# Layer 0's normalisation: sums beside y on VectorE, squares on ScalarE

## The chip, the cores and the metric

The kernel runs on all 8 cores of one Trainium2 chip. Each core works on two of the 16 graphs, and no core needs another one's result. The metric is device time in microseconds of the slowest core: 320.96 us before, the median of 3 runs (320.57 to 321.19). A core has five engines with a queue of its own each, which work in the order of their programs and wait for one another by semaphores: TensorE (PE, with its weight loads as PEld), VectorE (DVE), ScalarE (ACT), GpSimd (POOL) and SyncE (SP), which issues transfers.

## The reference

Four layers over graphs of N = 1024 nodes with D = 256 features. Each adds a graph layer to `x` and normalises the sum over the features:

```python
x = _layernorm(x + _L0_gnn_ref(x, adj, ...))   # then layers 1, 2, 3

def _layernorm(x, axis=-1, eps=1e-5):
    m = jnp.mean(x, axis=axis, keepdims=True)
    v = jnp.var(x, axis=axis, keepdims=True)
    return (x - m) / jnp.sqrt(v + eps)

def _L0_gnn_ref(x, adj, theta, W_h, W_t, b_t):
    norm = ((jnp.sum(jnp.abs(adj), axis=-1) + 1e-06) ** (-0.5))[..., None]
    f_hom = jnp.einsum('bnd,de->bne', x, theta) * norm
    f_hom = jnp.einsum('bnm,bmd->bnd', adj, f_hom) * norm
    f_het = jnp.einsum('bnd,de->bne', x, W_h)
    gate = jax.nn.sigmoid(jnp.einsum('bnd,de->bne', x, W_t) + b_t)
    return jax.nn.elu(gate * f_hom + (1.0 - gate) * f_het)
```

Layer 2 is like layer 0. Layer 1 multiplies three times in a chain by the adjacency, each row divided by its sum, and adds the four terms with weights. Layer 3 multiplies by a weight and by the adjacency.

## The kernel before

A graph is kept as T = 8 tiles of 128 nodes, 256 features wide. Two tiles make a pair u (0 to 3), in which the normalisation works. The work is a list of eight steps, places 0 to 7: layer 0 for slot 0 and slot 1 (the core's two graphs), then layer 1 for both, layer 2, layer 3. Each engine has one program over these steps, and the order in it is written out by hand: a call that stands at "tile t" of a loop is queued behind everything of earlier tiles.

In a step, `x` is turned by TensorE (line 451) into banks of PSUM; ScalarE copies the turned tile as a high part `xt_hi` (line 685, `turned`), and VectorE takes the low part `xt_lo` (line 971, also `turned`). TensorE multiplies both by the weights (`through_weights`, lines 494 and 508). ScalarE copies the product as `f_hi` (line 810, `high_part`) and VectorE makes its remainder `f_lo` (line 1015). Then TensorE multiplies by the adjacency (line 561, `product`), tile by tile, into three banks; the first two or three tiles of a step are begun together. In the same loop, behind the product of tiles 3 to 6, it turns the pairs of the next step (line 568). The third and fourth of these turns wait for VectorE's `xt_lo` of the pair two before (line 446), as the two turn banks are used in rotation.

In layer 0 VectorE reads a product into `mixed` (line 1050), adds the gated `side` per pair (line 1054), and calls `residual`: `y = max(mixed, 0) + x` (line 1079), `y = (expo - 1) + y` (line 1083) for the pair, with `expo` the exponential that ScalarE makes (lines 776 and 778, `exponential`), then the statistics of each tile (lines 1097 and 1098) and their mean and variance (line 1102). GpSimd turns these into a factor and a shift per node (`inverse_deviation`, lines 1229 to 1238: add, multiply by -1, power, multiply), and ScalarE applies them (line 785, `normalise`), which writes `x`. The pairs 0 and 1 of a step are treated within its own product, the pairs 2 and 3 in the next step.

Around the change, at places 1 and 2: on ScalarE, `normalise(before, 2)` and `normalise(before, 3)` of slot 0 stand at tiles 1 and 4 of slot 1's product, `turned` for layer 1 at tiles 3 to 6, `exponential` at 3, 5 and 7, `normalise(step, 0)` at 7. On VectorE, `residual(before, 2)` and `(before, 3)` stand at tiles 0 and 2, `turned` at 3 to 6, `residual(step, 0)` and `(step, 1)` at 3 and 5. At place 2, layer 1's first product, the links of the chain on VectorE make `f_lo` (line 1015) and add to `side` (line 1029), and ScalarE makes `f_hi` from the product (line 873). In layer 0 VectorE and ScalarE also go over the rows of the adjacency as they arrive (`mask`, line 932, and `degrees`, line 714), and a tile of rows is asked for when both have done with the one whose buffer it takes (line 390).

Of the kernel before, what the change touches and what calls it, by code (L numbers as in the profile page):

```python
# [14 lines left out]
ALU = mybir.AluOpType  # L15
ACT = mybir.ActivationFunctionType
# [116 lines left out]
def gnn_stack(nc, x, adj_rows, adj_t, weights, small, out):  # L133
# [9 lines left out]
    with ExitStack() as ctx:  # L143
# [43 lines left out]
        mean_var = sb("mean_var", [P, T, 2])  # L187
        rstd = sb("rstd", [P, T])
# [91 lines left out]
        dve_stats = signal("dve_stats", every(PAIRS))  # L280
        dve_mean = signal("dve_mean", every(PAIRS))
# [399 lines left out]
        def _(act):  # L681
# [98 lines left out]

            def normalise(step, u):

                for t in (2 * u, 2 * u + 1) if (step.place, u) != (len(ORDER) - 1, PAIRS - 1) else (2 * u,):
                    act.wait_ge(pool_shift.sem, pool_shift.at(step, u + 1))
                    last = nc.scalar.activation(xs[step.slot][:, t, :], y_buffer(step, u)[:, t % 2, :], ACT.Identity,  # L785
                                                scale=rstd[:, t:t + 1], bias=shift[:, t:t + 1])
                last.then_inc(act_x.sem, 1)
# [37 lines left out]
            for step in FRONT:  # L825
# [30 lines left out]
                if before is not None and not step.gated:  # L856
                    normalise(before, 1)
                    if step.layer == LAST:
                        normalise(before, 2)
                for stage in range(step.last_stage + 1):  # L860
                    for t in range(T):
                        for tile in looked_at(step, True, t):
                            degrees(*tile)
                        if step.place == 1 and t in (1, 4):
                            normalise(before, 2 + t // 4)
                        if before is not None and not step.gated and stage == 0:
# [9 lines left out]
                        else:  # L876
# [7 lines left out]
                            if step.gated and t in (3, 5, 7):  # L884
                                exponential(step, t // 2 - 1)
                    if step.place == 0:

                        act.wait_ge(load_second, 16)
                        split_weights(range(FIRST, EARLY))
# [32 lines left out]
        def _(dve):  # L922
# [135 lines left out]
            def statistics_free(step, u):  # L1058
                if u:
                    dve.wait_ge(dve_mean.sem, dve_mean.at(step, u))  # L1060
                elif step.before():
# [9 lines left out]
            def residual(step, u):  # L1071
# [4 lines left out]
                if step.gated:  # L1076
# [5 lines left out]
                    dve.wait_ge(act_exp.sem, act_exp.at(step, u + 1))  # L1082
                    nc.vector.scalar_tensor_tensor(to, expo[:, u % 2], -1.0, to, ALU.add,  # L1083
# [103 lines left out]
        def _(pool):  # L1187
# [39 lines left out]
            def inverse_deviation(step, u):  # L1227
                pool.wait_ge(dve_mean.sem, dve_mean.at(step, u + 1))
# [147 lines left out]
```

## Time and profile before

| | |
|---|---|
| median of 3 runs | 320.96 us |
| the profiled execution's own time | 320.19 us |
| its span on the slowest core | 318.3 us |
| PE busy | 293.1 us (92%) |
| DVE busy | 215.7 us (68%) |
| ACT busy | 168.2 us (53%) |
| POOL busy | 123.4 us (39%) |
| transfers | about 300 GB/s until 72 us, little after |

The span is from the first to the last instruction of the slowest core, and the profiled execution's own time is 1.9 us longer. The shares are means over stages with different limits. So a wait is looked up in its stage: who stood still there, and for whom. Times in the rows are microseconds from the start of the span; "idle before" names what the engine waited for.

### The profile page before, as it was taken

The page shows a single profiled execution, that of the slowest core. Times are in us where ns is not written, and L with a number is a line of the kernel's source. Part 1 is how long each engine was busy: PE and PEld are TensorE (multiplying, and loading weights), DVE is VectorE, ACT ScalarE, POOL GpSimd, SP SyncE. Part 2 cuts the span into 40 slices and gives each one's busy share as a digit, 9 for nine tenths or more (in the row PEclk, how much of TensorE's full clock was granted, in tenths as well). Part 3 has the DMA queues.
Part 4 walks back from the last instruction along what each step waited for, and adds up shares of the span by engine and source line. Part 5 has one row for each costly group of instructions (what it writes and reads, how often), then busy time and mean ns, then how long its engine had stood idle before and what let it go on. Part 6 is the DMA issues. An engine that isn't in the chain of part 4 may idle for free.

```text
span 318.3 us, 5768 instructions; the slowest of 8 cores (315.5 to 318.3 us)
## 1 busy us (share of the span) xinstructions
PE 293.1 (92%) x2116; PEld 274.9 (86%) x2116; DVE 215.7 (68%) x473; ACT 168.2 (53%) x359; POOL 123.4 (39%) x214
## 2 busy tenths in 40 slices
PE   2699898979989899999999999999999999989990
PEld 1588797868979899999999999989998998878990
DVE  0679289768997775368764437684797569964463
ACT  2679759787666342124532202497269873643332
POOL 0243627226648500015840001435133423866633
PEclk9999999999999999999999999999999999999996
DMA  7999999981000000000000000000000000000032
GB/s 154 279 349 321 307 309 332 309 275 63 2 1 2 0 2 0 2 0 2 1 2 0 2 0 2 0 2 2 2 0 3 0 0 3 0 0 2 16 151 100
DMA packets 6845, 23.85 MB, mean 75 GB/s; under 512 B 672, under 2 KB 1056, under 8 KB 6560
## 3 DMA queue, kind: packets, MB, share of 16 engines
q1 hardware_dynamic: 4608, 15.08, 15.4%
q0 software_dynamic: 2208, 8.39, 8.6%
q8 instruction: 18, 0.29, 0.4%
q14 instruction: 11, 0.09, 0.1%
HBM read 21.37 MB, written 2.10 MB: 74 GB/s over the span
## 4 chain that ended last, share of the span: by engine, by line
PE 56%; DVE 17%; DMA 12%; issue 5%; POOL 4%; ACT 3%; SPq 1%; DVEq 0%; POOLq 0%; ACTq 0%
PE product_ps L561 33%; DMA stage_adj<-in_adj_rows 8%; PE x_ps L494 6%; PE product_ps L611 6%; DMA adj<-in_adj_t 4%; DVE y L1083 2%; PE product_ps L494 2%; DVE mixed L1050 2%; DVE y L1079 2%; PE logit_ps L508 2%; PE product_ps L508 2%; PE turn_ps L451 2%; DVE xt_lo L971 2%; PE x_ps L631 1%; DVE stats L1097 1%
## 5 line engine op out<-in xcount | busy, mean ns | idle before, releaser
L561 PE MATMUL product_ps<-f_hi,adj 128*128 128x256 f32 x640 | 158.0, 287 | 3.0 <-DVE side L1029 1.1
L561 PE MATMUL product_ps<-f_lo,adj 128*128 128x256 f32 x640 | 155.1, 283 | 0.0
L561 PEld LDWEIGHTS product_ps<-f_hi,adj 128*128 128x128 f32 x640 | 122.6, 192 | 4.9 <-DVE side L1029 1.5
L561 PEld LDWEIGHTS product_ps<-f_lo,adj 128*128 128x128 f32 x640 | 122.8, 192 | 0.0
L1231 POOL TENSOR_SCALAR rstd<-mean_var 128x2 f32<-128x2 f32 x32 | 8.6, 268 | 129.8 <-DVE mean_var L1102 129.0
L785 ACT ACTIVATE x<-y,shift,rstd 128x256 f32<-128x256 f32 x63 | 34.4, 593 | 43.9 <-POOL shift L1237 43.9
L685 ACT ACTIVATE xt_hi<-turn_ps 128x512 fp32r<-128x512 f32 x24 | 14.0, 594 | 42.6 <-PE turn_ps L451 42.6
L1015 DVE SCALAR_TENSOR_TENSOR f_lo<-product_ps,norms,f_hi 128x256 fp32r<-128x256 f32 x40 | 19.2, 480 | 25.4 <-ACT f_hi L873 25.1
L873 ACT ACTIVATE f_hi<-product_ps,norms 128x256 fp32r<-128x256 f32 x32 | 14.5, 471 | 34.9 <-PE product_ps L561 34.9
L1029 DVE SCALAR_TENSOR_TENSOR side<-product_ps,norms,side 128x256 f32<-128x256 f32 x48 | 22.6, 475 | 9.7 <-PE product_ps L561 9.7
L494 PE MATMUL x_ps<-w_hi,xt_hi 128*128 128x512 f32 (+1 forms) x64 | 24.5, 383 | 4.0 <-DVE w_lo L1108 3.8
L611 PE MATMUL product_ps<-adj,f_hi 128*128 128x512 f32 (+1 forms) x80 | 26.6, 349 | 0.2 <-DVE f_lo L977 0.2
L611 PE MATMUL product_ps<-adj,f_lo 128*128 128x512 f32 (+1 forms) x80 | 26.5, 348 | 0.0
L1235 POOL TENSOR_TENSOR rstd<-rstd,minus_half 128x2 f32<-128x2 f32 x32 | 24.2, 756 | 2.7
L494 PE MATMUL x_ps<-w_lo,xt_hi 128*128 128x512 f32 (+1 forms) x64 | 24.2, 378 | 0.0
L494 PE MATMUL x_ps<-w_hi,xt_lo 128*128 128x512 f32 (+1 forms) x64 | 23.9, 374 | 0.0
L1050 DVE SCALAR_TENSOR_TENSOR mixed<-product_ps,norms,gate 128x256 f32<-128x256 f32 x32 | 14.8, 474 | 10.5 <-PE product_ps L561 10.5
L971 DVE TENSOR_TENSOR xt_lo<-turn_ps,xt_hi 128x512 fp32r<-128x512 f32 x24 | 16.3, 684 | 7.7 <-ACT xt_hi L685 7.7
L714 ACT ACTIVATE f_hi<-stage_adj 128x1024 fp32r<-128x1024 f32 x16 | 17.1, 1067 | 6.3 <-DMA stage_adj<-in_adj_rows 6.2
L1224 POOL TENSOR_TENSOR side<-side,stage_adj 128x512 f32<-128x512 f32 x12 | 16.0, 1339 | 10.2 <-ACT gate L767 10.2
L932 DVE SCALAR_TENSOR_TENSOR abs_adj<-stage_adj,abs_adj 128x1024 int32<-128x1024 int32 x14 | 17.1, 1218 | 4.2 <-DMA stage_adj<-in_adj_rows 4.0
L451 PE MATMUL turn_ps<-identity,x 128*128 128x128 f32 x96 | 15.0, 285 | 5.3 <-DMA x<-in_x 5.2
(126 smaller groups left out, 598.4 us busy)
## 6 DMA issues: line engine op xcount, KB each, us to landing
stage_adj<-in_adj_rows SPq DMA_DIRECT2D x16, 512.0 KB, 11.2
adj<-in_adj_t POOLq DMA_DIRECT2D x8, 512.0 KB, 10.0
adj<-in_adj_t POOLq DMA_DIRECT2D x2, 2048.0 KB, 18.3
x<-in_x SPq DMA_DIRECT2D x4, 512.0 KB, 7.6
stage_adj<-in_weights SPq DMA_DIRECT2D x1, 1024.0 KB, 6.4
out<-x SPq DMA_DIRECT2D x1, 1024.0 KB, 3.9
out<-x SPq DMA_DIRECT2D x3, 256.0 KB, 2.9
gate<-in_weights SPq DMA_DIRECT2D x1, 512.0 KB, 7.7
```

The source lines that it names most:

```text
L451: last = nc.tensor.transpose(turn_ps[u % 2][:, k, t * P:(t + 1) * P], xs[s][:, 2 * u + t, k * P:(k + 1) * P], identity[:, :])
L494: last = nc.tensor.matmul(x_bank(step, t)[:, 0:width * D], x_part[:, k, tile], w_part[:, k, first:first + width, :], start=n == 0, stop=n ...
L561: last = nc.tensor.matmul(product_bank(step, stage, t), block, f, start=(m == 0 and part is f_hi), stop=(m == T - 1 and part is f_lo))
L611: last = nc.tensor.matmul(unit_bank(step, i)[:, at:at + width], f, block, start=(m == 0 and part is f_hi), stop=(m == T - 1 and part is f_lo))
L714: nc.scalar.activation(unread, stage_adj[:, r, :].rearrange("p (t d) -> p t d", d=D), ACT.Abs, accum_out=sums[:, step.slot, 0, m:m + 1]).t ...
L785: last = nc.scalar.activation(xs[step.slot][:, t, :], y_buffer(step, u)[:, t % 2, :], ACT.Identity, scale=rstd[:, t:t + 1], bias=shift[:, ...
L932: nc.vector.scalar_tensor_tensor(odd_bits, tile, SIGN_OR_LOW_BITS, odd_bits, ALU.bitwise_and, ALU.bitwise_or).then_inc(dve_masked.sem, 1)
L971: nc.vector.tensor_tensor(xt_lo[:, :, at], turn_ps[u % 2][:, :, :], xt_hi[:, :, at].bitcast(F32), ALU.subtract).then_inc(dve_xt.sem, 1)
L1015: nc.vector.scalar_tensor_tensor(f_lo[:, b, t, :], source, scale, f_hi[:, b, t, :].bitcast(F32), ALU.mult, ALU.subtract).then_inc(dve_f.se ...
L1029: nc.vector.scalar_tensor_tensor(side[:, t, :], source, norms[:, s, CONV + stage + 1, t:t + 1], side[:, t, :], ALU.mult, ALU.add).then_inc ...
L1050: nc.vector.scalar_tensor_tensor(mixed[:, u % 2, t % 2, :], source, norm_of(step, t), gate[:, t, :], ALU.mult, ALU.mult).then_inc(dve_last ...
L1235: nc.gpsimd.tensor_tensor(at, at, minus_half[:, 0:2], ALU.pow).then_inc(pool_rstd.sem, 1)
```

## The change

In layer 0 alone, line 1083 becomes two instructions, one per tile, which also give the sum of `y` over the features. The statistics on VectorE (lines 1097, 1098 and 1102) are no longer run there. ScalarE gets a new function `spread`, which waits for these sums, makes minus the mean from them, and squares `y` minus the mean for each tile with the sum of the squares as a second output; the squares themselves are written over `expo`. GpSimd's `inverse_deviation` for layer 0 waits for ScalarE instead of VectorE and has three instructions instead of four. The calls of `spread` stand at written places in ScalarE's loops: for slot 0 at tiles 4 and 7 of its own product and 0 and 3 of slot 1's, for slot 1 at tiles 4 and 7 of its own, ahead of layer 1's first product and at its tile 3. The other layers are as before.

```diff
--- before.py
+++ after.py
@@ -185,6 +185,9 @@
         odd_graph = sb("odd_graph", [1, SLOTS], I32)
         stats = sb("stats", [P, 2, 6])
         mean_var = sb("mean_var", [P, T, 2])
+        y_sums = sb("y_sums", [P, T])
+        minus_mean = sb("minus_mean", [P, T])
+        squares = sb("squares", [P, T])
         rstd = sb("rstd", [P, T])
         shift = sb("shift", [P, T])
 
@@ -277,8 +280,10 @@
         dve_last = signal("dve_last", every(T))
         dve_act = signal("dve_act", {0: PAIRS, 1: PAIRS, 2: PAIRS})
         dve_y = signal("dve_y", {0: PAIRS, 1: PAIRS, 2: PAIRS})
-        dve_stats = signal("dve_stats", every(PAIRS))
-        dve_mean = signal("dve_mean", every(PAIRS))
+        dve_stats = signal("dve_stats", {1: PAIRS, 2: PAIRS, LAST: PAIRS})
+        dve_mean = signal("dve_mean", {1: PAIRS, 2: PAIRS, LAST: PAIRS})
+        act_minus_mean = signal("act_minus_mean", {0: PAIRS})
+        act_squares = signal("act_squares", {0: PAIRS})
 
         pool_shifted = signal("pool_shifted", {0: PAIRS})
         pool_norm = signal("pool_norm", {0: PAIRS})
@@ -776,6 +781,17 @@
                 nc.scalar.activation(expo[:, u % 2], mixed[:, u % 2], ACT.Relu, scale=-1.0).then_inc(act_relu.sem, 1)
                 act.wait_ge(act_relu.sem, act_relu.at(step, u + 1))
                 nc.scalar.activation(expo[:, u % 2], expo[:, u % 2], ACT.Exp, scale=-1.0).then_inc(act_exp.sem, 1)
+
+
+            def spread(step, u):
+                act.wait_ge(dve_y.sem, dve_y.at(step, u + 1))
+                nc.scalar.activation(minus_mean[:, 2 * u:2 * u + 2], y_sums[:, 2 * u:2 * u + 2], ACT.Copy,
+                                     scale=-1.0 / D).then_inc(act_minus_mean.sem, 1)
+                act.wait_ge(act_minus_mean.sem, act_minus_mean.at(step, u + 1))
+                for t in (2 * u, 2 * u + 1):
+                    last = nc.scalar.activation(expo[:, u % 2, t % 2, :], y_buffer(step, u)[:, t % 2, :], ACT.Square,
+                                                bias=minus_mean[:, t:t + 1], accum_out=squares[:, t:t + 1])
+                last.then_inc(act_squares.sem, 1)
 
 
             def normalise(step, u):
@@ -855,14 +871,24 @@
                     end_sums(step)
                 if before is not None and not step.gated:
                     normalise(before, 1)
+                    if before.layer == 0:
+                        spread(before, 2)
                     if step.layer == LAST:
                         normalise(before, 2)
                 for stage in range(step.last_stage + 1):
                     for t in range(T):
                         for tile in looked_at(step, True, t):
                             degrees(*tile)
+                        if step.place == 1 and t == 0:
+                            spread(before, 2)
+                        if step.place == 1 and t == 3:
+                            spread(before, 3)
+                        if step.layer == 0 and t == 4:
+                            spread(step, 0)
                         if step.place == 1 and t in (1, 4):
                             normalise(before, 2 + t // 4)
+                        if step.place == 2 and stage == 0 and t == 3:
+                            spread(before, 3)
                         if before is not None and not step.gated and stage == 0:
                             if step.layer == CHAIN and t in (2, 4):
                                 normalise(before, 1 + t // 2)
@@ -883,6 +909,8 @@
                                     turned(step.after(), t - 3)
                             if step.gated and t in (3, 5, 7):
                                 exponential(step, t // 2 - 1)
+                            if step.layer == 0 and t == 7:
+                                spread(step, 1)
                     if step.place == 0:
 
                         act.wait_ge(load_second, 16)
@@ -1058,7 +1086,7 @@
             def statistics_free(step, u):
                 if u:
                     dve.wait_ge(dve_mean.sem, dve_mean.at(step, u))
-                elif step.before():
+                elif step.before().layer:
                     dve.wait_ge(dve_mean.sem, dve_mean.at(step.before(), PAIRS))
 
 
@@ -1080,6 +1108,13 @@
                                                    ALU.add).then_inc(dve_act.sem, 1)
                     dve.wait_ge(dve_act.sem, dve_act.at(step, u + 1))
                     dve.wait_ge(act_exp.sem, act_exp.at(step, u + 1))
+                    if step.layer == 0:
+                        for t in (2 * u, 2 * u + 1):
+                            last = nc.vector.scalar_tensor_tensor(to[:, t % 2, :], expo[:, u % 2, t % 2, :], -1.0,
+                                                                  to[:, t % 2, :], ALU.add, ALU.add,
+                                                                  accum_out=y_sums[:, t:t + 1])
+                        last.then_inc(dve_y.sem, 1)
+                        return
                     nc.vector.scalar_tensor_tensor(to, expo[:, u % 2], -1.0, to, ALU.add,
                                                    ALU.add).then_inc(dve_y.sem, 1)
                 elif step.layer == CHAIN:
@@ -1225,6 +1260,18 @@
 
 
             def inverse_deviation(step, u):
+                if step.layer == 0:
+                    pool.wait_ge(act_squares.sem, act_squares.at(step, u + 1))
+                    pool.sem_inc(waits_apart, 1)
+                    at = rstd[:, 2 * u:2 * u + 2]
+                    nc.gpsimd.tensor_scalar(at, squares[:, 2 * u:2 * u + 2], 1.0 / D, LN_EPS, ALU.mult,
+                                            ALU.add).then_inc(pool_var.sem, 1)
+                    pool.wait_ge(pool_var.sem, pool_var.at(step, u + 1))
+                    nc.gpsimd.tensor_tensor(at, at, minus_half[:, 0:2], ALU.pow).then_inc(pool_rstd.sem, 1)
+                    pool.wait_ge(pool_rstd.sem, pool_rstd.at(step, u + 1))
+                    nc.gpsimd.tensor_tensor(shift[:, 2 * u:2 * u + 2], minus_mean[:, 2 * u:2 * u + 2], at,
+                                            ALU.mult).then_inc(pool_shift.sem, 1)
+                    return
                 pool.wait_ge(dve_mean.sem, dve_mean.at(step, u + 1))
                 pool.sem_inc(waits_apart, 1)
                 at = rstd[:, 2 * u:2 * u + 2]
```

## Rows read from the trace of the kernel before

**Rows 1.** Busy time by stretch: its length, then PE, PEld, DVE, ACT and POOL busy.
```profile
108.00:146.00 38.00, 37.85 (x317) 37.85 (x318) 22.57 (x51) 11.57 (x24) 2.31 (x7) 1.00 0.00 1
```

**Rows 2.** TensorE's waits: us in total, times, longest us.
```profile
PE product_ps L508 <- DVE mixed L1050: 1.4, 1, 1.4
...
PE product_ps L561 <- DVE side L1029: 1.1, 2, 0.8
...
PE product_ps L494 <- DVE mixed L1050: 0.8, 1, 0.8
```

**Rows 3.** Timeline of ScalarE, 36 to 72 us: start, duration, instruction, [idle before].
```profile
67.00 1.06 ACT L714 ACTIVATE f_hi<-stage_adj 128x1024 fp32r<-128x1024 f32 x1 [1.20 <-DMA stage_adj<-in_adj_rows]
```

**Rows 4.** Timeline of TensorE, 86 to 120 us.
```profile
87.86 0.63 PE L451 MATMUL turn_ps<-identity,x 128*128 128x128 f32 x4
...
93.36 0.38 PE L494 MATMUL product_ps<-w_hi,xt_hi 128*128 128x256 f32 x1 [0.81 <-DVE mixed L1050]
...
94.52 0.35 PE L494 MATMUL x_ps<-w_hi,xt_hi 128*128 128x256 f32 x1 [0.17 <-DVE f_lo L1015]
...
108.15 0.39 PE L561 MATMUL product_ps<-f_hi,adj 128*128 128x256 f32 x1 [0.81 <-DVE side L1029]
```

**Rows 5.** Timeline of VectorE, 72 to 114 us.
```profile
79.55 0.69 DVE L1079 SCALAR_TENSOR_TENSOR y<-mixed,x 128x512 f32<-128x512 f32 x1
...
80.27 0.69 DVE L1083 SCALAR_TENSOR_TENSOR y<-expo,y 128x512 f32<-128x512 f32 x1
...
82.06 0.85 DVE L1050 SCALAR_TENSOR_TENSOR mixed<-product_ps,norms,gate 128x256 f32<-128x256 f32 x2
...
87.04 0.68 DVE L971 TENSOR_TENSOR xt_lo<-turn_ps,xt_hi 128x512 fp32r<-128x512 f32 x1
```

**Rows 6.** VectorE's groups by line and shape: busy us, mean ns, idle before.
```profile
L932 DVE SCALAR_TENSOR_TENSOR abs_adj<-stage_adj,abs_adj 128x1024 int32<-128x1024 int32 x14 | 17.1, 1218 | 4.2 <-DMA stage_adj<-in_adj_rows 4.0
```

**Rows 7.** ScalarE's groups by line and shape.
```profile
L785 ACT ACTIVATE x<-y,shift,rstd 128x256 f32<-128x256 f32 x63 | 34.4, 593 | 43.9 <-POOL shift L1237 43.9
...
L761 ACT ACTIVATE gate<-gate 128x256 f32<-128x256 f32 x32 | 13.1, 426 | 0.1
...
L778 ACT ACTIVATE expo<-expo 128x512 f32<-128x512 f32 x16 | 10.1, 633 | 0.5
...
L714 ACT ACTIVATION_READ_ACCUMULATOR f_hi<-stage_adj 128x1 f32 x16 | 3.2, 198 | 0.0
```

**Rows 8.** Timeline of ScalarE, 72 to 114 us.
```profile
77.28 0.24 ACT L755 ACTIVATE sums<-sums 128x8 f32<-128x8 f32 x1
...
81.11 1.09 ACT L785 ACTIVATE x<-y,shift,rstd 128x256 f32<-128x256 f32 x2 [3.59 <-POOL shift L1237]
...
82.11 0.58 ACT L685 ACTIVATE xt_hi<-turn_ps 128x512 fp32r<-128x512 f32 x1
...
85.92 1.06 ACT L685 ACTIVATE xt_hi<-turn_ps 128x512 fp32r<-128x512 f32 x2
...
91.19 0.36 ACT L810 ACTIVATE f_hi<-x_ps 128x256 fp32r<-128x256 f32 x1
...
105.47 0.48 ACT L873 ACTIVATE f_hi<-product_ps,norms 128x256 fp32r<-128x256 f32 x1 [1.44 <-PE product_ps L561]
```

**Rows 9.** Timeline of GpSimd, 72 to 114 us.
```profile
78.78 0.22 POOL L1231 TENSOR_SCALAR rstd<-mean_var 128x2 f32<-128x2 f32 x1
...
80.88 0.20 POOL L1237 TENSOR_TENSOR shift<-shift,rstd 128x2 f32<-128x2 f32 x1
...
107.53 0.23 POOL L1231 TENSOR_SCALAR rstd<-mean_var 128x2 f32<-128x2 f32 x1 [0.74 <-DVE mean_var L1102]
...
108.92 0.19 POOL L1237 TENSOR_TENSOR shift<-shift,rstd 128x2 f32<-128x2 f32 x1
```

**Rows 10.** Timelines of VectorE and GpSimd, 103 to 107 us.
```profile
104.48 1.67 DVE L1083 SCALAR_TENSOR_TENSOR y<-expo,y 128x512 f32<-128x512 f32 x1
...
103.88 1.73 POOL L1255 TENSOR_TENSOR side<-f_hi,f_lo 128x512 f32<-128x512 f32 x1
```

## Prediction

> **What bounds the kernel now.** I read the waits of TensorE first: a change to VectorE, ScalarE and GpSimd can only pay where TensorE stops for them. It runs almost without a gap later: in the stretch from 108 to 146 us it is busy 37.85 of 38.00 us [rows 1]. So whatever TensorE's position is at 108 us, it carries to the end one to one. In and just after layer 0 its waits for VectorE are three [rows 2]: 1.4 us for `mixed` (line 1050) ahead of slot 1's logits, 0.8 us for the last `mixed` of slot 1 ahead of layer 1's weights, and 0.8 us for `side` (line 1029) in the first chain product.
>
> The first of the three is worth nothing. Behind it both engines wait for the last tiles of adjacency rows from memory: ScalarE idles 1.20 us ahead of the tile of 67.00 [rows 3], and the logits that TensorE needs next are queued behind the mask of that tile. I followed ScalarE by the same prices as below: it enters slot 1's weight loop some 2 us later, has used up the delay in its waits for four such tiles, of which this is the last, and starts it on time. The transfers don't move either, as that queue always holds another one. So I count from 72 us on, where slot 1's product and the end of slot 0's normalisation run side by side.
>
> What can be won there is read from the timeline of TensorE [rows 4]: 0.81 us ahead of 93.36, about 0.44 us between the end of that tile's six matmuls (0.72 us) and 94.52, and 0.81 us ahead of 108.15: 2.06 us.
>
> **What VectorE saves.** One `residual` is 2.51 us now, from 79.55 (line 1079) to the next `mixed` at 82.06 [rows 5]: 0.72 each for lines 1079 and 1083, the other 1.07 for two statistics, their wait and two aggregates. The change splits line 1083 in two halves of 128x256. Between line 932 (1024 columns, 1.218 us) and line 1083 (512 columns, 0.69 us) [rows 5, 6], 256 columns come to about 0.27 us, so a half takes 0.42 us. The next instruction starts about 0.08 earlier, at 0.34. What VectorE asks for an accumulator output no row shows. The bounds are nothing and, by the nearest row, ScalarE's reading of its accumulator (0.198 us [rows 7], half of it overlapped): I take 0.10 a half on the engine and 0.20 until it can be signalled. A `residual` then holds VectorE 0.72 + 2 x 0.44 = 1.6 us, 0.9 less, and `y` is there 0.72 + 0.44 + 0.62 = 1.78 us after its start.
>
> **What ScalarE gains.** `spread` is one Copy of 128x2 (0.24, as the 128x8 Copy of 77.28 [rows 8]) and two Squares with a pointer as bias. With constants such a tile takes 0.426 and with two pointers 0.593 [rows 7], so one pointer gives 0.51, 0.42 to the next start, plus 0.10 for reading the accumulator. With a wake-up of 0.03, as from 81.08 on GpSimd [rows 9] to 81.11 [rows 8], one `spread` holds ScalarE 0.03 + 0.24 + 2 x 0.52 = 1.3 us, or 1.1 if the reading hides wholly. It stands in ScalarE's one queue: what lies behind it waits for VectorE's `y` as well.
>
> **What GpSimd saves.** Its four small instructions took 2.30 us beside VectorE (78.78 to 81.08) and 1.58 alone (107.53 to 109.11) [rows 9]. One of about 0.29 goes: 1.3 to 2.0; I take 1.9 with the wake-up beside VectorE, 1.6 later.
>
> **The sum, in order of time.** ScalarE is free at 77.5 after the Copy of 77.28 [rows 8]. `spread(0,2)` to 78.8; GpSimd to about 80.9 (78.8 + 0.1 + 1.9, rounded); `normalise(0,2)` 80.9 to 81.9, where it was at 81.11 [rows 8]. The `y` of slot 0's last pair is ready by then, so `spread(0,3)` runs to 83.2, and only behind it comes `turned(2,0)`, to 83.8: it began at 82.11 [rows 8]. VectorE subtracts until 84.4, and the `residual` of slot 1's first pair has its `y` at 86.2. At the next tile the new order on ScalarE is `spread(1,0)`, `normalise(0,3)`, `turned(2,1)`: 86.2 + 1.3 + 1.0 + 0.6 = 89.1. Before, that activation ran at 85.92 without waiting for this `y` [rows 8]. VectorE has been idle since about 86.4; its subtraction runs from 89.1 instead of 87.04 [rows 5], and TensorE's turn of layer 1's last pair (line 446 waits for just this) moves from 87.86 [rows 4] by 2.1 us to 90.0. This is the step on which the forecast hangs: what VectorE has saved it spends waiting for ScalarE.
>
> From there TensorE has 4.7 us of work to where it stood at 92.55, now 94.65. VectorE needs 0.4 + 0.1 + 0.6 + 0.6 + 1.6 + 0.4 + 0.6 + 0.45 from 89.7: 94.45, so the old 0.81 us is gone, TensorE being 1.3 late at the fourth weight tile. ScalarE: 89.1 + 0.55 + 1.25 (`exponential`, two of 0.63 [rows 7]) + 0.55 + 1.0 (`normalise(1,0)`) + 1.25 + 1.3 (`spread(1,1)`) = 94.95, then `f_hi` of the first tile, which ran at 91.19 [rows 8], to 95.33, its remainder to 95.8: the fifth weight tile starts at 95.85 instead of 94.52, 1.3 late.
>
> In the first chain product the links of the first two tiles end at 104.85 instead of 103.55; the last `residual` of slot 1 takes 0.9 less than 3.7, so the third link ends at 108.5, just ahead of TensorE (107.34 + 1.3 = 108.65). The second 0.81 is won: 0.5 late. But `spread(1,3)` now stands ahead of `f_hi` of the fourth tile, which ran at 105.47 [rows 8]; it waits for `y` at about 107.7 and ends at 109.0, then GpSimd to 110.7, `normalise(1,3)` to 111.7, the fifth `f_hi` to 112.15, its remainder and link to 113.0, where the eighth tile of TensorE would start at 112.5. Another 0.5. Sum: +1.0 us. The profiled execution took 320.19 us, so it would be 321.2; it lies 0.77 under the median 320.96, and the same step from the median gives 322.0.
>
> **Two rules weighed.** Line 1083 took 1.67 us at 104.48, when GpSimd's line 1255 had started at 103.88 and itself took 1.73 [rows 10]: two instructions that each read two tiles held one another up. The Trainium skill, "SBUF — State Buffer", section "SBUF: two separate sides", has the two engines share one pair of ports, which one of them holds for a whole instruction; these rows agree. By that rule a split instruction could lose the ports in the middle.
>
> Full rate of one column in 1.04 ns is what lines 932 and 1083 show (0.53 us for 512 columns [rows 5, 6]), without an accumulator. The Trainium skill, "Vector Engine (DVE) Microarchitecture Reference", section "Points that are easy to get wrong", says that this instruction runs at half throughput with two sources that are not bf16, for want of a port for the accumulator; no row here has one.
>
> **The rivals.** (a) *Faster: VectorE's saving wins.* With the low ends (1.1 for a `spread`, GpSimd 1.3, no price for the sums on VectorE) the turn is at 88.3, 0.45 late; the fifth weight tile comes 0.4 early and the 0.81 at 108 goes too: -1.2, 319.8. It decides at the turn: less than about 1 us late there, and the 2.06 us pay for it. For it: VectorE is busy without a break from 78 to 101. Against: `y` to the turned pair is 1.3 + 1.0 + 0.6 on one queue even so. Chance 0.17.
> (b) *No difference beyond 0.2%* (0.64 us, about what a measurement of this kernel can tell from none): the middle of these prices, the turn 1.5 late, +0.3, 321.3. Chance 0.30.
> (c) *Slower by about twice the sum: the halves.* Either GpSimd gets in between two halves (one more of its instructions, 1.3 us, at three `residual`s in 79 to 108, of which about half reaches TensorE), or a half costs VectorE 0.27 more than the 0.42, so 0.69. The second adds 0.5 to the `y` of each of the two pairs on the chain. Both end at +2.0 to +2.4, 323.2. For it: the stretched rows of lines 1083 and 1255. Against: two halves stand back to back without a wait. With it goes the case that nothing is saved, an accumulator costing VectorE the 0.5 a half that the statistics cost. Chance 0.13 for all three.
>
> **How the numbers follow.** The forecast has 0.40, (c) 0.13, (b) 0.30, (a) 0.17. Slower by over 0.2% is 0.40 + 0.13 = 0.53, within 0.30, faster 0.17. The time is 322.0. The range leaves out the outer half of (a) and the outer part of (c): 320.2 to 323.4, from -0.8 to +2.4.
>
> **What would show it.** Right: ScalarE idle ahead of the Copy of `minus_mean` at slot 1's tile 4, the activation of `xt_hi` near 89 instead of 85.9, an idle VectorE ahead of line 971's second subtraction of 2 us, TensorE's wait for `xt_lo` ahead of its last turn, no wait for `mixed` near 94. Wrong: that turn within 1 us of 87.86 makes it (a); a half of 0.7 us or over 1 us beside GpSimd makes it (c). A later stretch than 114 us that changes by more than 0.3 us would show a step that I have missed.

## The result and the profile after

The changed kernel takes 322.32 us (median of 20 runs, 320.22 to 323.32), the kernel before 320.61 us on the same chip (median of 20). The ratio is 1.0049, with a 95% interval of 1.0035 to 1.0064: slower by 1.6 us. The forecast was 322.0. All ratios and their intervals are taken from executions in which no die of the chip is slowed by a lower clock, the medians from all, and on the chip of three of the experiments (two calls moved, three moved, the halves alone) cores 0 to 3 have a mean clock of about 0.98 in every execution, of the kernel before too. The engine shares moved as meant: VectorE has 5.2 us less to do than in the table of before, GpSimd 4.1 us less, ScalarE 8.8 us more. TensorE's busy time rose by 2.8 us with the same 2116 matmuls, and its clock row has a slice below 9 in the middle of the span. Part 1 and the clock row of part 2 of the page of after (span 320.6 us, the execution's own time 322.47):

```profile
PE 295.9 (92%) x2116; PEld 276.6 (86%) x2116; DVE 210.5 (66%) x465; ACT 177.0 (55%) x399; POOL 119.3 (37%) x206
...
PEclk9999999999979999999999999999999999999997
```

TensorE's waits of after (us in total, times, longest) answer to [rows 2]. The 0.8 for the last `mixed` ahead of layer 1's weights is gone; the last turn now waits 2.0 us for `xt_lo`; and in place of the 0.8 for `side` in the first chain product stands a wait of 0.4 there, two tiles later. The other wait for `side`, 0.25 us near 167 and 169 us, is the same in both kernels:

```profile
PE turn_ps L456 <- DVE xt_lo L999: 2.0, 1, 2.0
...
PE product_ps L566 <- DVE side L1057: 0.7, 2, 0.4
```

**A ruler.** The start of slot 1's product hangs on transfers, and lies between 69.4 and 73.6 us on the eight cores of one execution. So I measure each core from the matmul on the marks in that product (line 459 before, 464 after) to TensorE's first turn for layer 1's second slot, and call it M. TensorE's timeline of the kernel before, core 7, gives M = 137.05 - 73.05 = 64.00:

```profile
73.05 0.19 PE L459 MATMUL turn_ps<-marks,ones 128*1 128x1 f32 x2
...
107.07 0.28 PE L561 MATMUL product_ps<-f_lo,adj 128*128 128x256 f32 x1
...
137.05 0.60 PE L451 MATMUL turn_ps<-identity,x 128*128 128x128 f32 x4
```

All 8 cores of before have 64.00 to within 0.01. TensorE's timeline of after, core 6 (the slowest), answers to [rows 4], and gives M = 139.29 - 73.56 = 65.73:

```profile
73.56 0.19 PE L464 MATMUL turn_ps<-marks,ones 128*1 128x1 f32 x2
...
90.27 0.63 PE L456 MATMUL turn_ps<-identity,x 128*128 128x128 f32 x4 [1.96 <-DVE xt_lo L999]
...
90.86 0.28 PE L566 MATMUL product_ps<-f_lo,adj 128*128 128x256 f32 x1
90.97 0.29 PE L566 MATMUL product_ps<-f_hi,adj 128*128 128x256 f32 x1
...
92.19 0.41 PE L566 MATMUL product_ps<-f_lo,adj 128*128 128x256 f32 x1
92.41 0.42 PE L566 MATMUL product_ps<-f_hi,adj 128*128 128x256 f32 x1
...
94.74 0.28 PE L499 MATMUL x_ps<-w_hi,xt_lo 128*128 128x256 f32 x1
...
114.23 0.39 PE L566 MATMUL product_ps<-f_hi,adj 128*128 128x256 f32 x1 [0.40 <-DVE side L1057]
...
139.29 0.60 PE L456 MATMUL turn_ps<-identity,x 128*128 128x128 f32 x4
```

The eight cores fall into two groups. Cores 2, 3, 4 and 7 have M = 64.84 to 64.89, so +0.85. Cores 0, 1, 5 and 6 have 65.73 to 65.80, so +1.75. What parts them is in the rows above: matmuls that start 0.11 us apart at 90.9 are 0.22 apart at 92.3. The granted clock of that stretch, after, core 6 (from:to, length, PE, PEld, DVE, ACT and POOL busy, granted clock, DMA share, GB/s):

```profile
90.00:91.00 1.00, 0.73 (x7) 0.76 (x8) 0.96 (x3) 0.97 (x3) 0.00 (x0) 1.00 0.00 0
91.00:92.00 1.00, 1.00 (x9) 1.00 (x8) 1.00 (x3) 1.00 (x4) 0.00 (x0) 0.65 0.00 0
92.00:93.00 1.00, 1.00 (x6) 1.00 (x6) 0.96 (x4) 1.00 (x3) 0.00 (x0) 0.50 0.00 0
...
94.00:95.00 1.00, 1.00 (x8) 1.00 (x8) 0.96 (x3) 0.93 (x4) 0.00 (x0) 0.64 0.00 0
95.00:96.00 1.00, 1.00 (x11) 1.00 (x10) 0.79 (x2) 0.61 (x2) 0.80 (x2) 1.00 0.00 0
```

From just after the wait of 1.96 us the clock goes from 1.00 (2.4 GHz) to 0.50 (1.2 GHz) and is back by 95 us. From 88 to 98 us it is 0.83 on cores 0, 1, 5 and 6, and 1.00 on the others. In the kernel before it is 1.00 from 84 to 112 us on all eight. What the fall costs is read against core 3 of the same execution, whose clock stays (marks at 72.19):

```profile
91.87 0.28 PE L499 MATMUL x_ps<-w_hi,xt_lo 128*128 128x256 f32 x1
...
94.51 0.35 PE L499 MATMUL x_ps<-w_hi,xt_hi 128*128 128x256 f32 x1 [0.21 <-DVE f_lo L1043]
```

The same matmul of layer 1's weights starts 19.68 us behind the marks on core 3 and 21.18 on core 6 (94.74): 1.50 us are lost while the clock is low. Only 0.89 of it is left in M, because the rest falls into waits that core 3 has: the one ahead of the fifth weight tile (94.51) doesn't arise on core 6, which takes 0.43 off, and two short pauses behind it change by 0.18 in sum.

Now ScalarE of after, core 6, which answers to [rows 8]:

```profile
86.61 0.20 ACT L788 ACTIVATE minus_mean<-y_sums 128x2 f32<-128x2 f32 x1 [0.98 <-DVE y L1113]
...
87.84 1.08 ACT L801 ACTIVATE x<-y,shift,rstd 128x256 f32<-128x256 f32 x2
88.83 1.05 ACT L690 ACTIVATE xt_hi<-turn_ps 128x512 fp32r<-128x512 f32 x2
...
95.06 0.38 ACT L826 ACTIVATE f_hi<-x_ps 128x256 fp32r<-128x256 f32 x1
...
108.93 0.20 ACT L788 ACTIVATE minus_mean<-y_sums 128x2 f32<-128x2 f32 x1 [2.60 <-DVE y L1113]
```

This is the queue that the prediction named: `spread(1,0)` stands 0.98 us for VectorE's `y`, holds ScalarE 1.23 us (86.61 to 87.84), `normalise(0,3)` takes another 0.99, and only at 88.83 comes the high part that VectorE and TensorE wait for. VectorE's timeline shows the other half, with the halves of line 1083 (now 1113), and answers to [rows 5]:

```profile
80.06 0.69 DVE L1107 SCALAR_TENSOR_TENSOR y<-mixed,x 128x512 f32<-128x512 f32 x1
80.78 0.42 DVE L1113 SCALAR_TENSOR_TENSOR y<-expo,y 128x256 f32<-128x256 f32 x1
81.13 0.08 DVE L1113 DVE_READ_ACCUMULATOR y<-expo,y 128x1 f32 x1
81.13 0.42 DVE L1113 SCALAR_TENSOR_TENSOR y<-expo,y 128x256 f32<-128x256 f32 x1
...
81.47 0.87 DVE L1078 SCALAR_TENSOR_TENSOR mixed<-product_ps,norms,gate 128x256 f32<-128x256 f32 x2
...
89.43 0.69 DVE L999 TENSOR_TENSOR xt_lo<-turn_ps,xt_hi 128x512 fp32r<-128x512 f32 x1 [2.46 <-ACT xt_hi L690]
...
98.75 0.88 DVE L1113 SCALAR_TENSOR_TENSOR y<-expo,y 128x256 f32<-128x256 f32 x1
...
99.56 1.51 DVE L1113 SCALAR_TENSOR_TENSOR y<-expo,y 128x256 f32<-128x256 f32 x1
```

A `residual` is now 1.41 us (80.06 to 81.47) where it was 2.51, and what VectorE saves in this stretch it spends in an idle of 2.46 us for ScalarE.

### The profile page after: what moved, and what is told of

Same layout as the page of the kernel before. It is cut to its first block, busy times and chain, and to the rows that moved or that the text cites. A ratio compares the mean times of both kernels' runs of the same rounds, so it can differ in the third digit from the quotient of the medians.

```text
span 320.6 us, 5776 instructions; the slowest of 8 cores (315.5 to 320.6 us)
## 1 busy us (share of the span) xinstructions
PE 295.9 (92%) x2116; PEld 276.6 (86%) x2116; DVE 210.5 (66%) x465; ACT 177.0 (55%) x399; POOL 119.3 (37%) x206
## 4 chain that ended last, share of the span: by engine, by line
PE 55%; DMA 13%; DVE 12%; ACT 8%; POOL 5%; issue 4%; SPq 1%; POOLq 0%; DVEq 0%; ACTq 0%
PE product_ps L566 31%; DMA stage_adj<-in_adj_rows 8%; PE x_ps L499 7%; PE product_ps L616 6%; DMA adj<-in_adj_t 4%; PE product_ps L499 2%; ACT x L801 2%; PE turn_ps L456 2%; PE product_ps L513 2%; PE logit_ps L513 2%; ACT expo L792 2%; PE x_ps L636 1%; DVE y L1107 1%; DVE mixed L1078 1%; POOL adj L1225 1%
## 5 line engine op out<-in xcount | busy, mean ns | idle before, releaser
L1278 POOL TENSOR_SCALAR rstd<-mean_var 128x2 f32<-128x2 f32 x24 | 6.1, 253 | 120.2 <-DVE mean_var L1137 119.7
L1043 DVE SCALAR_TENSOR_TENSOR f_lo<-x_ps,norms,f_hi 128x256 fp32r<-128x256 f32 x24 | 11.6, 481 | 11.3 <-ACT f_hi L826 11.1
```

The source lines that it names most:

```text
L1043: nc.vector.scalar_tensor_tensor(f_lo[:, b, t, :], source, scale, f_hi[:, b, t, :].bitcast(F32), ALU.mult, ALU.subtract).then_inc(dve_f.se ...
```

## The experiments

Each is given with its edit against the kernel named; M is that of the eight cores of its profiled execution, and each time stands against the kernel before on the same chip.

### One order alone: the turn first

Against after, `spread(1,0)` goes behind `turned` of the third pair:

```diff
-                        if step.layer == 0 and t == 4:
+                        if step.place == 0 and t == 4:
                             spread(step, 0)
...
                                     turned(step.after(), t - 3)
+                            if step.place == 1 and t == 4:
+                                spread(step, 0)
```

> Measure M: from the matmul of the marks (near 73 us) to TensorE's first turn for layer 1's second slot. Before: 64.00 us on every core; after: 64.85 on four cores, 65.75 on the four whose granted clock fell behind the wait at the last turn. The edit moves spread(1,0) at slot 1's tile 4 behind normalise(0,3) and turned(2,1). Theory (ScalarE's queue makes the turn late): the wait of 1.96 us ahead of the last turn goes, no core loses its clock there, VectorE's last mixed of slot 1 ends 1.1 us earlier than before; but spread(1,1) still stands ahead of layer 1's first f_hi, so TensorE now waits near the fifth weight tile, 0.2 later than before: M 63.7 to 64.0. Rival (VectorE's halves or the mere load of ScalarE cost the time): the turn stays 1 us late or more, M 64.5 to 65.7.

320.56 us against 320.73, ratio 1.0014 (0.9991 to 1.0037). M is 63.96 to 64.01 on all cores: within 0.04 that of before, from one call moved by two places. The turn stands 14.73 us behind the marks without a wait (14.81 before, 16.71 after). No core's clock falls. ScalarE and VectorE, core 0:

```profile
86.58 0.57 ACT L690 ACTIVATE xt_hi<-turn_ps 128x512 fp32r<-128x512 f32 x1
87.06 0.19 ACT L788 ACTIVATE minus_mean<-y_sums 128x2 f32<-128x2 f32 x1
```
```profile
87.19 0.69 DVE L1001 TENSOR_TENSOR xt_lo<-turn_ps,xt_hi 128x512 fp32r<-128x512 f32 x1 [0.48 <-ACT xt_hi L690]
```

VectorE's idle of 2.46 is down to 0.48, so the whole loss of after hangs on this order. But nothing is won over before yet, and that the two are so nearly equal is chance: other waits make up this M, above all 1.43 us ahead of the fifth weight tile, behind `spread(1,1)`:

```profile
94.86 0.36 PE L499 MATMUL x_ps<-w_hi,xt_hi 128*128 128x256 f32 x1 [1.43 <-DVE f_lo L1045]
```

### Without `spread`

Against after, `spread` returns at once, and GpSimd's first instruction waits for `y` instead; the kernel leaves out the mean and the variance of layer 0, for which GpSimd takes constants:

```diff
             def spread(step, u):
-                act.wait_ge(dve_y.sem, dve_y.at(step, u + 1))
...
+                return
...
-                    pool.wait_ge(act_squares.sem, act_squares.at(step, u + 1))
+                    pool.wait_ge(dve_y.sem, dve_y.at(step, u + 1))
```

> Leaves out the variance of layer 0: spread does nothing, GpSimd takes its factor from constants as soon as y is there, in three instructions. So ScalarE has the load of before and VectorE that of after. Theory: VectorE's saving is real and was lost only to ScalarE; all three waits of 0.81, 0.44 and 0.81 go: M 61.9 to 62.3 against 64.00 before, the time 2 us under before. Rival (the halves cost VectorE what the statistics did, beside GpSimd or by the accumulator): M 63.5 or more.

318.20 us against 320.73, ratio 0.9928 (0.9904 to 0.9951). M is 61.10 to 61.12 on six cores, 2.9 below before (61.50 and 61.64 on cores 3 and 2, whose granted clock is 0.81 until about 75 us), and TensorE has no wait between the ends of the ruler. So where ScalarE does nothing for them, VectorE's and GpSimd's savings together are worth 2.9 us, and the eight calls of `spread`, as placed, cost 3.75 of TensorE's time (64.85 - 61.10) plus the clock.

### `spread` alone

Against before, the eight calls of `spread` at the places of after, with VectorE's statistics kept and the squares unused:

```diff
+            def spread(step, u):
+                act.wait_ge(dve_y.sem, dve_y.at(step, u + 1))
...
+                        if step.layer == 0 and t == 4:
+                            spread(step, 0)
...
+                            if step.layer == 0 and t == 7:
+                                spread(step, 1)
```

> The kernel before with the eight spreads added at the places that they have in the change, their results unused (the bias from a constant); VectorE and GpSimd as before. Theory: the load of ScalarE alone makes the turn 1.8 late, the fifth weight tile 1.7, and none of the waits for VectorE pays it back; with the wait at the chain's fourth f_hi M is 65.9 to 66.3, more where the clock falls. Rival (ScalarE has room for it, the change's loss is VectorE's): M within 0.5 of 64.00.

323.67 us against 320.73, ratio 1.0105 (1.0078 to 1.0133). M is 65.76 to 65.81, 0.1 under the expectation; the turn waits 1.85 us and the old waits of 0.8 for `mixed` and `side` are there again. So with `spread` at these places what VectorE and GpSimd save brings 0.94 (65.79 to 64.85), a third of what it brings without. The two parts don't add: -2.90 and +1.79 would give -1.1, and after has +0.85. That fits ScalarE's queue: VectorE's `y` comes earlier by its saving, but `spread`, `normalise` and the high part stand behind it one after the other, and VectorE waits for the last of them. On cores 1, 2, 4 and 6 the clock fell behind the wait of 1.85; their M is no longer, as the whole 1.5 us that the low clock costs falls into two waits that the others have: that of 0.8 for `mixed` and the one of 0.17 behind it, which by the gaps between starts are worth 1.07 and 0.41.

### TensorE's last turn one tile later

Against after, on TensorE alone:

```diff
-                        if stage == step.last_stage and 3 <= t < 3 + PAIRS and after.layer != LAST:
-                            turn(after, t - 3)
+                        if stage == step.last_stage and after.layer != LAST:
+                            last_turn = 7 if step.place == 1 else 6
+                            if 3 <= t < 6 or t == last_turn:
+                                turn(after, min(t, 6) - 3)
```

> The change as it is, but in slot 1 TensorE issues the last turn for layer 1 behind the product of tile 7 instead of ahead of it, so that the wait of 1.96 us is filled with that product. Theory: the end is set by ScalarE's and VectorE's chain (last subtraction, residual, last mixed, spread(1,1), first f_hi), which doesn't move, so TensorE waits 1.8 us a little later, at the fourth and fifth weight tile, and M is 64.8 on the cores whose clock stays and up to 0.9 more where it falls. Rival (the wait ahead of the turn is itself the loss): M 63 or less, and no clock falls.

322.13 us against 320.73, ratio 1.0046 (1.0028 to 1.0064). M is 64.82 to 64.85 on six cores: that of after. The turn has no wait, but 1.65 us stand ahead of the fourth weight tile, for `mixed`, and the fifth starts 22.32 us behind the marks, as in after. So TensorE's order isn't what costs: ScalarE and VectorE are late, whichever matmul has to meet it. On the other two cores, 5 and 7, the clock fell behind that wait, and M is 65.94 to 65.96: of the same 1.5 us that the low clock costs, 1.1 stay in M here.

### The other calls of `spread` moved too

Against the turn first, `spread(1,1)` goes behind layer 1's fourth `f_hi` (the next `exponential`, which writes the same buffer as its squares, waits for it):

```diff
                     high_part(step, t)
+                    if step.place == 2 and t == 3:
+                        spread(before, 1)
...
+                            if step.place == 2:
+                                act.wait_ge(act_squares.sem, act_squares.at(before, 2))
+                                act.sem_inc(waits_apart, 1)
                             exponential(before, PAIRS - 1)
...
-                            if step.layer == 0 and t == 7:
+                            if step.place == 0 and t == 7:
                                 spread(step, 1)
```

> As e1, and spread(1,1) no longer stands at tile 7 of slot 1's product but behind the fourth f_hi of layer 1. Theory (what stands ahead in ScalarE's queue): the wait of 1.43 us at the fifth weight tile falls to 0.1 or so, that tile starts at 20.3 us behind the marks instead of 21.5, and M is 62.7 (e1: 64.0; no spread at all: 61.1). Rival (ScalarE's load, wherever it stands): later f_hi or GpSimd's first terms, which queue behind its wait for these squares, come as much later, and M stays at 63.5 or more.

And on top of it, `spread(1,3)` one tile later and `normalise(1,3)` two:

```diff
-                        if step.place == 2 and stage == 0 and t == 3:
+                        if step.place == 2 and stage == 0 and t == 4:
                             spread(before, 3)
...
-                            if step.layer == CHAIN and t in (2, 4):
+                            if step.layer == CHAIN and t in ((2, 6) if step.place == 2 else (2, 4)):
```

> As e5, and in layer 1's first product spread(1,3) stands behind the fourth f_hi (tile 4) and normalise(1,3) at tile 6. Theory: the last wait of TensorE for VectorE's side, at the eighth tile, goes; M 62.1 to 62.3, and the time 1.5 to 2 us under before, so faster than both kernels. Rival: the displaced normalise holds back later f_hi of that product, M as in e5 or more.

321.84 and 321.54 us against 322.52, ratios 0.9993 (0.9973 to 1.0013) and 0.9985 (0.9961 to 1.0010). M is 63.76 to 63.84 and 63.11 to 63.19: both about 1 us over the expectation. The fifth weight tile did come earlier, 20.35 us behind the marks, but then both kernels wait 1.17 us for `side`, which I had not foreseen. VectorE in that place, second of the two kernels, core 7, and GpSimd beside it:

```profile
101.98 1.77 DVE L1114 SCALAR_TENSOR_TENSOR y<-mixed,x 128x512 f32<-128x512 f32 x1
103.78 0.88 DVE L1120 SCALAR_TENSOR_TENSOR y<-expo,y 128x256 f32<-128x256 f32 x1
...
104.60 1.50 DVE L1120 SCALAR_TENSOR_TENSOR y<-expo,y 128x256 f32<-128x256 f32 x1
```
```profile
101.91 1.29 POOL L1309 TENSOR_TENSOR side<-f_hi,f_lo 128x512 f32<-128x512 f32 x1
103.41 0.98 POOL L1313 TENSOR_SCALAR side<-side,constants 128x512 f32<-128x512 f32 x1 [0.21 <-POOL side L1309]
104.36 1.46 POOL L1309 TENSOR_TENSOR side<-f_hi,f_lo 128x512 f32<-128x512 f32 x1
```

The `residual` of slot 1's last pair takes 4.05 us (101.98 to 106.03) instead of 1.41: each of its three instructions ends 0.27 to 0.55 us behind one of GpSimd's (103.75, 104.66 and 106.10 behind 103.20, 104.39 and 105.82), as if it could begin only there. The third link of the chain is queued behind them.

### The halves alone

Against before, line 1083 in two halves, without sums, and the statistics kept:

```diff
-                    nc.vector.scalar_tensor_tensor(to, expo[:, u % 2], -1.0, to, ALU.add,
-                                                   ALU.add).then_inc(dve_y.sem, 1)
+                    if step.layer == 0:
+                        for t in (0, 1):
+                            last = nc.vector.scalar_tensor_tensor(to[:, t, :], expo[:, u % 2, t, :], -1.0,
+                                                                  to[:, t, :], ALU.add, ALU.add)
+                        last.then_inc(dve_y.sem, 1)
```

> The kernel before with only line 1083 of layer 0 in two halves, without sums, the statistics kept. Theory (GpSimd takes the ports between two halves): where it is busy on two tiles, the pair takes 2.2 us instead of 1.2 to 1.7, else 0.77 instead of 0.69; M 64.6 to 65.1. Rival (two halves stand back to back and lose nothing): M 64.0 to 64.3.

One run: 326.82 us against 322.52. M is 67.03 to 67.07, 3.0 over before, where 0.6 to 1.1 was expected. VectorE and GpSimd of it, core 7, and behind them the whole instruction of before beside the same GpSimd work:

```profile
75.03 2.84 DVE L1085 SCALAR_TENSOR_TENSOR y<-expo,y 128x256 f32<-128x256 f32 x2
...
81.22 1.88 DVE L1085 SCALAR_TENSOR_TENSOR y<-expo,y 128x256 f32<-128x256 f32 x2
...
87.04 0.76 DVE L1085 SCALAR_TENSOR_TENSOR y<-expo,y 128x256 f32<-128x256 f32 x2
```
```profile
74.80 4.23 POOL L1230 TENSOR_TENSOR side<-side,stage_adj 128x512 f32<-128x512 f32 x3 [3.76 <-ACT gate L767]
...
81.19 1.28 POOL L1230 TENSOR_TENSOR side<-side,stage_adj 128x512 f32<-128x512 f32 x1
```
```profile
74.62 1.68 DVE L1083 SCALAR_TENSOR_TENSOR y<-expo,y 128x512 f32<-128x512 f32 x1
```

Two halves take 0.76 us alone, 1.88 beside one long instruction of GpSimd and 2.84 beside three; the whole one takes 0.69 alone [rows 5] and 1.68 beside the same work. Each half is held up anew. But the 3.0 isn't the price of the halves alone: the 1.88 has no whole instruction to stand against, as in before line 1083 ran there ahead of GpSimd's instruction of 81.03 and took its 0.69 [rows 5]. VectorE, late by the first pair, met GpSimd a second time. Without VectorE's saving there is nothing to pay for that, and each loss is passed on: TensorE waits 0.61 us for `mixed` already 6.0 us behind the marks, 0.87 at the turn, 0.88 for the fourth weight tile, 1.04 for `f_lo` and 0.79 for `side`.

### The last `residual` later

Against the kernel with three calls moved, VectorE's `residual` of slot 1's last pair goes from tile 2 of layer 1's first product to tile 4, behind two more links of the chain, with `spread` and `normalise` one tile later:

```diff
-                        if step.place == 2 and stage == 0 and t == 4:
+                        if step.place == 2 and stage == 0 and t == 5:
                             spread(before, 3)
...
-                            if step.layer == CHAIN and t in ((2, 6) if step.place == 2 else (2, 4)):
+                            if step.layer == CHAIN and t in ((2, 7) if step.place == 2 else (2, 4)):
...
-                        if step.layer == CHAIN and stage == 0 and t == 2:
+                        if step.layer == CHAIN and stage == 0 and t == (4 if step.place == 2 else 2):
                             residual(before, 3)
```

> As e6, and in layer 1's first product VectorE treats slot 1's last pair at tile 4 instead of tile 2, with spread(1,3) at tile 5 and normalise(1,3) at tile 7. Theory: the wait of 1.17 us that e6 kept (TensorE's sixth tile for VectorE's side, behind a residual stretched to 4.0 us by GpSimd) goes, as the residual now stands where VectorE has room and GpSimd is nearly through: M 61.9 to 62.1, the time 1.5 to 2 us under before. Rival (any place of this residual beside GpSimd's first terms holds the links back): a wait of 0.6 us or more at the seventh or eighth tile, M 62.7 or more.

318.18 us against 320.91, ratio 0.9905 (0.9877 to 0.9934): faster than both kernels. M is 61.68 to 61.69 on all cores, 2.3 below before and 0.2 below the expectation, with one wait left, 0.21 us ahead of the fifth weight tile. VectorE in that place, core 4:

```profile
106.11 0.76 DVE L1114 SCALAR_TENSOR_TENSOR y<-mixed,x 128x512 f32<-128x512 f32 x1
106.90 0.88 DVE L1120 SCALAR_TENSOR_TENSOR y<-expo,y 128x256 f32<-128x256 f32 x1
...
107.71 0.41 DVE L1120 SCALAR_TENSOR_TENSOR y<-expo,y 128x256 f32<-128x256 f32 x1
```

The same three instructions take 1.95 us instead of 4.05, as GpSimd has nearly done with its products, and two links have gone ahead of them. So with these places the change gains 2.3 us of TensorE's time, and the places of five calls decide between that and a loss. One rival is left: 1.43 of the 2.3 came with this last step, above all a move of VectorE's `residual`, and the kernel before has its wait of 0.81 at the same links. What that move alone would give before, no run shows.

### After once more

> The changed kernel once more, on the chip and beside the runs of the kernel before that e8 has. Theory: M 64.85 on every core, and about 0.9 more on those whose granted clock falls behind the wait at the last turn; the time 1 to 2 us over before. Rival (its loss was one chip's): no difference from before.

322.15 us against 320.91, ratio 1.0032 (1.0014 to 1.0051). M is 64.83 to 64.85 on cores 0, 3 and 4 and 65.74 to 65.77 on the other five. Which cores' clock falls changes from run to run: over the 12 timed runs, 47 of 96 spans have a mean clock below 0.990, 2 to 6 of the eight in each, and of the kernel before beside them 4 of 136. The spans below 0.990 have a mean of 318.81 us, the others 317.94, and those of before 317.01 at 0.990 or more. So the steps of M, +0.85 and +0.89 for the clock, are found again in whole spans: +0.93 and +0.87.

## Why the prediction came out

The time, 322.3, was forecast as 322.0, and the order of events up to the fifth weight tile was the one forecast. The difference to before was 1.6 us where 1.0 was forecast: the sum was 0.15 too large, and one loss was missing from it. The sum itself came out by two errors that nearly cancel: 0.47 too much up to the fifth weight tile, some 0.3 too little behind it. That the time itself is off by only 0.3 is in part luck: the step was added to 320.96, a median of three runs, and that of 20 is 320.61.

| step | predicted | measured |
|---|---|---|
| a half of line 1083, alone | 0.42, next start 0.44 later | 0.42, 0.35 later |
| one `residual`, alone | 1.6 | 1.41 |
| one `spread` | 1.3 | 1.23 |
| GpSimd beside VectorE, alone later | 1.9, 1.6 | 2.04, 1.26 |
| the turn | +2.1 | +1.90 |
| fourth weight tile | no wait | no wait |
| fifth weight tile | +1.33 | +0.86, at full clock |
| eighth tile of the chain's first product | new wait of 0.5 | new wait of 0.40 |
| sum | +1.0 | +0.85, clock apart |
| clock | nothing | +0.89 in M on half of the cores |

The two values of GpSimd come from its rows of after, core 6, which answer to [rows 9]: 79.56 to 81.60, and 110.45 to 111.71.

```profile
79.56 0.64 POOL L1267 TENSOR_SCALAR rstd<-squares 128x2 f32<-128x2 f32 x1 [0.42 <-ACT expo L792]
...
81.37 0.23 POOL L1272 TENSOR_TENSOR shift<-minus_mean,rstd 128x2 f32<-128x2 f32 x1
...
110.45 0.19 POOL L1267 TENSOR_SCALAR rstd<-squares 128x2 f32<-128x2 f32 x1 [0.87 <-ACT expo L792]
...
111.51 0.20 POOL L1272 TENSOR_TENSOR shift<-minus_mean,rstd 128x2 f32<-128x2 f32 x1
```

**The first wait, worth nothing.** Not settled by a run of its own, but the rows agree: the last tile of rows is 6.05 us ahead of the marks before (67.00 to 73.05, [rows 3]) and after (67.51 to 73.56), and ScalarE still idles 1.01 us for it. The marks themselves stand at 71.6 us in both kernels, as a mean of the eight cores. After, core 6:

```profile
67.51 1.06 ACT L719 ACTIVATE f_hi<-stage_adj 128x1024 fp32r<-128x1024 f32 x1 [1.01 <-DMA stage_adj<-in_adj_rows]
```

**The turn**, on which the forecast hung, held in mechanism and size: +1.90 for 2.1. Moving the one call away gave 14.73 and M = 64.0; moving TensorE's turn instead gave nothing.

**The fifth weight tile** was sized too late by 0.47. The turn came 0.2 earlier, and I had added up ScalarE's durations where successive starts count: from the end of the first high part to layer 1's first `f_hi` I had 5.85 (my terms even add up to 5.9). On core 3 of after it is 5.45 (88.02 to 93.47), as most activations start some 0.08 before the one ahead has ended. Against that, from this `f_hi` to the tile are 1.04 us, where I had 0.9.

**The 0.81 at 108** was called won, less 0.5. In truth nothing of it was won. From the fifth weight tile to the end of M it is 42.53 us in before, 42.52 in after, and 41.34 in the kernel without a wait in that stretch (the last `residual` later). The waits of that stretch were worth 1.19 us, by the gaps between starts 1.07 of it at the 0.81, and after gives all of it back: 0.66 in the wait of 0.40, and the rest in two pauses of 0.37 and 0.18 that are too short for an entry in the timeline.

**What waits are worth.** I took 2.06 us from the idle times; without `spread` 2.9 came back. An idle time in the rows understates the loss: the matmul ahead of the 108.15 of [rows 4] started at 107.07, so the gap between starts is 1.08 where 0.12 is normal, a loss of 0.96 for an idle time of 0.81, and the next start is 0.11 late as well. Rival (a), VectorE's saving wins, was priced at -1.2 with these idle times; with five calls moved the gain was 2.3, 0.4 of the difference by this and the rest by a fifth weight tile that comes 1.1 early where (a) had 0.4.

**The halves.** Rival (c), that GpSimd gets in between two halves, happened in all three `residual`s that stand beside long GpSimd work (1.41 + 1.51 us from 75.14 on, 0.88 + 1.51 and 0.88 + 1.50 later). By the prediction's own sign, over 1 us beside GpSimd, that is (c), but its price didn't come: the time that the statistics no longer take covered it, 2.96 us at 98.04 and 2.97 at 105.85. It is real, though: with the halves alone M is 3.0 us longer. The rule of the Trainium skill, "SBUF — State Buffer", section "SBUF: two separate sides", of one pair of ports that an instruction holds to its end, would make each half lose anew, and the rows of 75.03 and 103.78 agree. That of "Vector Engine (DVE) Microarchitecture Reference", section "Points that are easy to get wrong", half throughput for such an instruction with sums, is not what the rows show: two halves take 0.77 us with sums (80.78 to 81.55) and 0.76 without (the halves alone, 87.04).

**The clock** is the step that was missed. I priced a wait of TensorE at its own length; behind the new one of 1.96 us the clock fell to half on half of the cores. It slowed the matmuls by 1.50 us there, and 0.89 of that stayed in M, more than the whole sum on a full clock. As the metric is the slowest of eight cores, half of the cores are enough: the 1.6 us of the result lie between +0.85 and +1.75.

## What to carry to other kernels

When work moves to another engine, its new place in that engine's queue decides: follow what stands behind it to the engine that ends the stage, and put what that engine waits for first. Price a wait by the gap between starts and not by the recorded idle time, and ask of each new wait of TensorE whether the clock behind it holds. A loss, too, is priced at the end of the stretch: what falls into a later wait costs nothing. An instruction split in two beside a busy GpSimd can be held up twice.

## What the runs showed of the hardware

- In single profiled executions TensorE's clock fell to 0.50 for about 3 us behind one wait of 1.96 us on 4 and on 5 of 8 cores (after, twice), behind 1.85 on 4 (`spread` alone), behind 1.65 on 2 (the turn one tile later), and on none in the executions whose longest wait within M was 1.43 (the turn first) or less. Each time it slowed the matmuls by 1.5 us, of which 0.9, none and 1.1 stayed in M, by the waits that lay behind. In three executions one more core's clock fell ahead of the marks (without `spread`, the turn one tile later, the halves alone). What decides between the cores stays open.
- Reading VectorE's accumulator is a row of its own, 0.07 to 0.08 us, hidden beside the next instruction: two halves with sums start 0.35 us apart. Reading ScalarE's takes 0.18 to 0.20 us, about half of it hidden: 0.51 from the start of one Square to the next.
- Three VectorE instructions in a row can each be held up beside GpSimd: 4.05 us for work that takes 1.41 alone (three calls moved).
